# A two-layer GRU with a mixture of experts: which slots make all gates in one bank, where layer 0 is projected, the order of two waits, and the order of the last group's experts

## What was changed

`r_first` is false in slots 2, 7 and 12 of sixteen instead of 4 and 12. Layer 0's projection moves from slots 4 and 12 to slots 7 and 12. In `dve_h`, at step 8 of a chunk, the wait for `for_h` stands ahead of the wait for `pool`. In the last group all eight experts' up products and activations come first, into the `mixed` tile, and then all weighings and down products; the other groups keep their order.

```diff
--- before.py
+++ after.py
@@ -40,12 +40,12 @@
 def r_first(l, j):
 
 
-    return (j + LAG * l) % 8 != 4
+    return (j + LAG * l) % CH not in (2, 7, 12)
 
 
 def projection_pieces(l):
 
-    return {4: 0, 12: 1} if l == 0 else {0: 0, 1: 1}
+    return {7: 0, 12: 1} if l == 0 else {0: 0, 1: 1}
 
 
 def mixing_pieces():
@@ -415,9 +415,9 @@
 
             p, j = t // CH % 2, t % CH
             s = sets[l][p]
+            v.wait_ge(s["for_h"], 2 * (j + 1))
             if j == CH // 2:
                 v.wait_ge(s["pool"], 1)
-            v.wait_ge(s["for_h"], 2 * (j + 1))
             v.tensor_tensor_scan(step_cells(l, (j + 1) % CH, 0), factors[l][:, 2:], step_cells(l, j), 0.0, ALU.mult, ALU.add)\
                 .then_inc(s["h"], 1)
 
@@ -705,7 +705,7 @@
             def nonlinear(u):
                 kind, i = UNITS[u]
                 bank, done = ups[u % 2], f"up{u}_{1}{KT - 1}"
-                read = () if u < 2 else (last_hid(u - 2),)
+                read = () if u < 2 or kind == "e" and mix is mixtures[-1] else (last_hid(u - 2),)
                 if kind == "s":
 
                     mix.add("act", f"act{u}", (done,) + read, lambda act, col: act.activation(
@@ -720,7 +720,14 @@
                 else:
                     for m in range(KT) if LAST else (slice(0, KT),):
                         mix.add("act", f"act{u}_{m if LAST else KT - 1}", (done,) + read, lambda act, col, m=m: act.activation(
-                            act_t[u % 2][:, m], bank[:, m], ACT.Gelu))
+                            acted(u, m), bank[:, m], ACT.Gelu))
+
+            def acted(u, m):
+
+
+                if mix is not mixtures[-1]:
+                    return act_t[u % 2][:, m]
+                return mixed[:, m, TG * (u - SH):TG * (u - SH + 1)]
 
             def last_hid(u):
                 return f"hid{u}_{LAST}" if UNITS[u][0] == "s" else f"hid{u}_{KT - 1}{LAST}"
@@ -732,7 +739,7 @@
                     for m in range(KT):
                         for q in mix.pieces:
                             mix.add("dve", f"hid{u}_{m}{q}", (f"act{u}_{m if LAST else KT - 1}", f"down{u - 2}") + (("spread",) if i == m == q == 0 else ()),
-                                    lambda v, col, m=m, q=q: v.tensor_tensor(hid[u % 2][:, m, tokens(q)], act_t[u % 2][:, m, tokens(q)],
+                                    lambda v, col, m=m, q=q: v.tensor_tensor(hid[u % 2][:, m, tokens(q)], acted(u, m)[:, tokens(q)],
                                                                              c_all[:, i, tokens(q)], ALU.mult), even=u < len(UNITS) - 2)
 
             def down(u):
@@ -802,17 +809,25 @@
             down(SH - 2)
             down(SH - 1)
             mix.transfer("spread", "comb_t", 12)
-            for q in range(2):
-                up(SH + q)
-            for q in range(2):
-                nonlinear(SH + q)
-            for u in range(SH + 2, len(UNITS) + 2):
-                weigh(u - 2)
-                if SH + 2 <= u - 1 < len(UNITS):
-                    nonlinear(u - 1)
-                down(u - 2)
-                if u < len(UNITS):
+            if mix is mixtures[-1]:
+                for u in range(SH, len(UNITS)):
                     up(u)
+                    nonlinear(u)
+                for u in range(SH, len(UNITS)):
+                    weigh(u)
+                    down(u)
+            else:
+                for q in range(2):
+                    up(SH + q)
+                for q in range(2):
+                    nonlinear(SH + q)
+                for u in range(SH + 2, len(UNITS) + 2):
+                    weigh(u - 2)
+                    if SH + 2 <= u - 1 < len(UNITS):
+                        nonlinear(u - 1)
+                    down(u - 2)
+                    if u < len(UNITS):
+                        up(u)
             for m in range(KT):
                 for q in mix.pieces:
                     mix.add("dve", f"y{m}{q}", (f"down{len(UNITS) - 1}",), lambda v, col, m=m, q=q: v.scalar_tensor_tensor(
```

## The program it belongs to

```python
def gru_layer(x, Wih, Whh, bih, bhh):               # x: [B,T,256]
    xg = einsum('bti,gi->tbg', x, Wih) + bih
    def step(h, xt):
        hg = h @ Whh.T + bhh
        r = sigmoid(xr + hr); z = sigmoid(xz + hz)
        n = tanh(xn + r * hn)
        return (1 - z) * n + z * h
    ...
mixed = tanh(x @ W_in.T + b_in + ctx)
h1 = gru_layer(mixed, ...0); h2 = gru_layer(h1, ...1)
gate = sigmoid(ctx @ W_gate.T + b_gate)
x = x + (gate * h2 + h2) @ W_out.T + b_out
# mixture over N = 2048 tokens, D 256
shared = silu(x @ w1) * (x @ w3) @ w2               # hidden 512
s = sigmoid(concat(x, cond) @ router_W)             # 8 experts
combine = weights of the top 2 of s + router_bias, s_sel / sum(s_sel)
h = gelu(einsum('nc,ech->enh', x, W1e)); y = einsum('enh,ehc->enc', h, W2e)
x = x + (shared + einsum('ne,enc->nc', combine, y)) / 3
```

## Baseline

| | |
|---|---|
| median of three runs | 2190.52 us (2188.48 to 2190.92) |
| the profiled execution's own time | 2211.55 us |
| its span | 2209.8 us |
| TensorE busy | 2076.8 us (94%) |
| VectorE busy | 1843.8 us (83%) |
| ScalarE busy | 1202.8 us (54%) |
| GpSimd busy | 564.6 us (26%) |
| chain that ended last | PE 54%; DVE 29%; ACT 13%; issue 3% |
| matmuls of n and z or of all gates, L330 | 1367.9 us, 280 ns each |
| matmuls of r alone, L322 | 797.4 us, 225 ns each |

### One profiled run, no edit

The page is one execution under the profiler, slowest core; times in us unless marked ns, Lnnn a source line. Parts: engine busy times, 40 slices in busy tenths (PEclk is TensorE's granted clock), DMA queues, the critical chain, the costliest instruction groups (busy, mean ns, idle before and its releaser), DMA issues.

```text
span 2209.8 us, 163179 instructions
## 1 busy us (share of the span) xinstructions
PE 2076.8 (94%) x70480; PEld 1506.0 (68%) x70480; DVE 1843.8 (83%) x11225; ACT 1202.8 (54%) x6471; POOL 564.6 (26%) x2542
## 2 busy tenths in 40 slices
PE   6988899999999999999999999999999999999986
PEld 3666566677676776767666776667767866777765
DVE  4888889888888888888888888888888888888874
ACT  2555555555555555555555555555555555555541
POOL 1222232222322223222222223222232223222220
PEclk9999999999999999999999999999999999999999
DMA  5000000000000000000000000000000000000000
GB/s 216 5 4 5 5 5 5 24 5 5 9 5 24 5 5 10 5 24 5 10 5 24 5 5 10 5 24 5 5 9 24 5 10 5 5 21 9 5 17 18
DMA packets 10883, 32.83 MB, mean 15 GB/s; under 512 B 1368, under 2 KB 6832, under 8 KB 9136
## 3 DMA queue, kind: packets, MB, share of 16 engines
q1 hardware_dynamic: 10160, 22.38, 2.8%
HBM read 20.22 MB, written 2.16 MB: 10 GB/s over the span
## 4 chain that ended last, share of the span: by engine, by line
PE 54%; DVE 29%; ACT 13%; issue 3%; DMA 0%; SPq 0%; DVEq 0%; POOL 0%; POOLq 0%
PE bank L330 25%; PE bank L322 16%; PE bank L269 11%; DVE n_first L401 10%; DVE cells L421 8%; ACT factors L469 7%; ACT cells L473 5%; DVE r_pre L392 4%; DVE z_pre L402 4%; PE bank L303 3%; DVE bank L410 1%; DVE n_second L377 1%; DVE x L684 0%; PE bank L654 0%; DMA x_t<-in_x_t 0%
## 5 line engine op out<-in xcount | busy, mean ns | idle before, releaser
L330 PE MATMUL bank<-w_h,cells 128*22 128x128 f32 (+4 forms) x32768 | 1367.9, 280 | 23.7 <-DVE cells L421 14.6
L330 PEld LDWEIGHTS bank<-w_h,cells 128*22 128x22 f32 (+4 forms) x32768 | 861.2, 111 | 123.5 <-DVE cells L421 88.2
L322 PEld LDWEIGHTS bank<-w_h,cells 128*22 128x22 f32 (+4 forms) x28672 | 539.0, 113 | 528.6 <-DVE cells L421 499.7
L322 PE MATMUL bank<-w_h,cells 128*22 128x64 f32 (+4 forms) x28672 | 797.4, 225 | 88.1 <-DVE cells L421 67.2
L514 POOL TENSOR_SCALAR cells<-cells 128x4 f32<-128x4 f32 x2048 | 466.9, 228 | 1539.2 <-DVE cells L421 1538.2
L463 ACT ACTIVATE n_second<-r_pre 128x4 f32<-128x4 f32 x2048 | 426.3, 208 | 515.9 <-DVE r_pre L392 474.0
L469 ACT ACTIVATE factors<-z_pre 128x4 f32<-128x4 f32 x2048 | 429.5, 210 | 445.0 <-DVE z_pre L402 365.1
L401 DVE STREAM_TRANSPOSE n_first<-bank 128x64 f32<-128x64 f32 x2048 | 601.0, 293 | 41.5 <-PE bank L330 29.0
L421 DVE TENSOR_TENSOR_SCAN cells<-factors,cells 128x18 f32<-128x18 f32 x2048 | 396.6, 194 | 248.2 <-ACT cells L473 181.8
L392 DVE STREAM_TRANSPOSE r_pre<-bank 128x64 f32<-128x64 f32 x2048 | 481.3, 235 | 33.9 <-PE bank L322 23.9
L402 DVE STREAM_TRANSPOSE z_pre<-bank 128x64 f32<-128x64 f32 x2048 | 428.3, 209 | 0.0
(11 more groups left out here) (89 smaller groups left out, 558.5 us busy)
## 6 DMA issues: line engine op xcount, KB each, us to landing
c_all<-weights SPq DMA_DIRECT2D x6, 1024.0 KB
x_t<-in_x_t SPq DMA_DIRECT2D x4, 512.0 KB, 7.3
w_1e<-in_w_1e SPq DMA_DIRECT2D x1, 2048.0 KB
w_2e<-in_w_2e SPq DMA_DIRECT2D x1, 2048.0 KB
w_x<-in_w_x SPq DMA_DIRECT2D x2, 768.0 KB, 8.1
w_h<-in_w_h SPq DMA_DIRECT2D x2, 768.0 KB, 10.1
w<-in_w SPq DMA_DIRECT2D x3, 512.0 KB
out_y<-y SPq DMA_DIRECT2D x6, 256.0 KB, 2.6
```

What stands on the lines that cost most here:

```text
L322: mm = pe.matmul(r_sums[l][p][32 * g:32 * g + B * (j + 1)], state_tile(l, j, kt), w_h[l][:, kt, g, 2 * U:], start=False, stop=False, tile_ ...
L330: mm = pe.matmul(sums[l][p][32 * g:32 * g + B * (j + 1), 0:width], state_tile(l, j, kt), w_h[l][:, kt, g, 0:width], start=False, stop=Fals ...
```

## Measured

About level: a run takes 0.43% less time than it did.

The changed kernel takes 2180.97 us (median of four runs, 2178.9 to 2184.97); the kernel before, run beside it, takes 2190.72 us. The ratio is 0.9957, with a 95% interval of 0.9942 to 0.9972: about 9.5 us faster.

The account below looks back on a forecast made before the run. The prediction took each slot in the long middle to be bound by one layer's chain. Slots +6, waits -5 and last group -7.5 us summed to about -6.5 us, likeliest 2184 us, range 2172 to 2192.

Parts of the forecast that it names:

- A merged slot is bound by its longer chain: Long middle, layer 0: slot 4 gives back about 0.16 us, slot 7 loses about 0.17 us, slot 2 an estimated 0.12 us.
- The slots' part costs 6 us: Latency-bound part: the new merging and projection slots lose 0.13 us per sixteen slots over 48 chunks, 6 us.
- In the last quarter merging costs nothing: Last quarter, where mixture work fills TensorE: merged slots were expected to cost nothing.
- Swapping the waits gives 5 us: Step 8 of each layer and chunk: the swap removes 0.06 us 128 times, 7.7 us at most, 5 counted.
- The tail gives 7.5 us: Last group: six more experts' up products fill the gates' broadcast wait, down products end near 2199.5, 7.5 us saved.
- The sum: Whole kernel: 6 - 5 - 7.5, about -6.5 us, 2184 us; faster 0.68, within 0.2% 0.20, slower 0.12.
- The rival stated in the forecast: Swap gives nothing; merged slots 2 and 7 cost 16 us in the last quarter, against 7.5: 2199 us; slower 0.12.

## Review

### Why the forecast of the sum held and one of its terms did not

Forecast were 6.5 us less and about 2184 us; measured were about 9.5 us less and 2181 us. The largest part of the gain, and the main cause of the outcome being better than forecast, is the new slots: taken to cost 6 us, they gave 4.6 us when they alone were changed (ratio 0.9979, interval 0.9968 to 0.999), and what gave it is the supply of TensorE's instructions: TensorE stalled for 24.3 us then, against 30.5 to 35.7 us in three kernels with the old slots. The other two parts gave less by the clock than forecast: 3.5 us for the waits and 3 us for the last group, each alone. The three make 11 us. How the measured 9.5 us divide is not shown, as the unchanged kernel has no trace where it takes 2191 us; all parts were timed where it takes 2213 us.

Merging three slots in place of two takes 4,096 of TensorE's 140,960 matmuls and weight loads away, and TensorE then stalls less; a stall is idle time of its weight loads that no wait in the profile explains. Where the unchanged kernel takes 2213 us, the changed one takes 2195 us with 23.3 us of stalls; the changed one with slot 2 split again, 4,096 TensorE instructions more, takes 2206 us with 41.4 us; and the changed one with its up products in halves, 4,096 more at equal columns, takes 2237 us with 62.0 us. These steps of time go with the stalls, while the medians of the slots go the other way in the first and explain at most 6 us of the second.

What shows that it is the supply: queue 8, of the kind "instruction", moves 552 packets of 16,384 bytes in the kernel before and 536 in the changed one. 163,179 instructions in 9.04 + 1.40 MB of both instruction queues are 64 bytes each, so a packet holds 256 instructions; 140,960 / 256 is 550.6 and 136,864 / 256 is 534.6, so queue 8 carries TensorE's stream. The kernel with the halved up products has 86 gaps of over 0.25 us inside a group of loads, where no semaphore is waited for. The half in the middle of them ended 1.32 to 1.46 us after the end of a packet of queue 8 (median 1.39; 1.45 in the kernel before, 1.40 in the changed one run again), while packets come some 3.9 us apart. A chance distance would spread over all of that. Whether TensorE waits for the packet itself or for something else at the change from one block to the next is not separated; in the changed kernel run again the packets ahead of a stall took 1.20 us against 1.09 us for the others, by medians. The Trainium skill, page "Runtime: NRT & Kernel Launch", section "Instruction fetch mechanics", describes the same blocks of 16 KiB or 256 instructions, fetched by the sequencer's own queue; it also says that fetching is hidden because dispatch is slower than the refill. The measured stalls disagree for TensorE here, and the measurement decides.

Where the instructions stand counts as well as their number: five kernels with the same 140,960 stalled for 30.5, 35.6, 35.7, 41.4 and 62.0 us. Before, slots 13 to 3 and 5 to 11 were rows of seven split slots each, and slots 2, 3, 4 and 9 had means 0.07 to 0.11 us above their medians; with 7 and 12 alone merged, slots 4 and 5 of the row of ten split slots had the worst excess, 0.15 us. With 2, 7 and 12 merged the rows are four slots, or five, long and slots 3, 4 and 9 lie at most 0.04 us above. But where the unchanged kernel takes 2213 us, slots 5 and 7 then have 0.07 and 0.12 us, and the excess of all sixteen slots is 0.51 us a chunk against 0.55: in steps 160 to 800 it mostly moved. The gain that the traces show lies in the last quarter, where mixture work fills TensorE: from 1640 to 2150 us the stalls are 8.0 us with the slots alone and 6.4 in the changed kernel, against 14.1 in the unchanged one. That the row's length sets the stalls is a reading of these slots; no run varied it by itself.

Point by point:

- **A merged slot is bound by its longer chain.** Right, and under-sized in slot 2. The forecast took 0.12 us for slot 2, 0.17 for slot 7 and 0.16 back in slot 4; measured were 0.18, 0.19 and 0.18. It missed 0.04 us back in slot 3.
- **The slots' part costs 6 us.** Wrong, and this step failed: it priced a merge by its chain alone. With only the slots changed the kernel was 0.21% (4.6 us) faster, though its medians sum to 0.15 us more a chunk. The first three quarters of the steps leave room for a cost of up to 5 us: they took 1572.0 us against 1566.8, 1567.3 and 1572.3 in three kernels with the old slots. What the step left out is that a merged slot has 64 TensorE instructions fewer. The stalls could be seen in the profile before, as "issue" in the waits of the weight loads, 30.5 us; and the means of slots 2, 3, 4 and 9 stood 0.07 to 0.11 us above their medians.
- **In the last quarter merging costs nothing.** It gave time, which the sum put at nothing: with only the slots changed the last 256 steps took 539.6 us, 6 to 8 us less than in the three kernels with the old slots, and the stalls there were 8.0 us against 13.6 to 14.5. Part of it can be mixture work that moved with the projection; no run separates that.
- **Swapping the waits gives 5 us.** Right in mechanism and nearly in size: alone 0.16% (3.5 us, interval 0.9 to 6.0), slot 8 from 2.03 to 1.97 us and slot 12 from 2.21 to 2.16.
- **The tail gives 7.5 us.** Right in mechanism: from the first weighing to the last y 7.9 us instead of 15.3. The forecast's own figures, an end near 2199.5 where it was 2206.67, make 7.2 us; measured were 7.4. Part of the gain is TensorE's clock: before, it was granted 0.51 of full speed, the lower level of 1.2 GHz, from 2189 to 2196 us, and TensorE had stood idle from 2186.2 to 2191.9 us; with the up products in that wait it was granted 1.00 from 2168 to 2183 us. The timed gain of the tail alone was 3 us, with an interval from 0 to 6.4; in the first run of the changed kernel 2.6 us went back to gates that came later. Such late gates, 7.6 to 7.9 us of waiting instead of 5.0 to 5.3, were seen in three of five traces with the new order and in none of three with the old one, so the new order may cause them; that stays open.
- **The sum.** Forecast -6.5 us, measured about -9.5: that it came so near is in part luck, as the slots missed by some 10 us and the waits and the tail by 6 us the other way, by their timed gains alone. Where the unchanged kernel takes 2213 us the change is worth 0.82%, 18 us. By the traces there, the last 256 steps gave 9.2 us and the stretch behind the last state scan 7.2 us; why the whole gives more than the 11 us of its parts is not shown. The mean packet of instructions took 1.03 us in the changed kernel's first trace and 1.13 us in its second, which fits slower supply; why it is slower there is not settled.

The rival stated in the forecast, both chains delayed in the last quarter at 0.25 us a chunk and 2199 us in all, did not come about.

### What to carry to other kernels

Where TensorE works in many small matmuls, the number and the place of its instructions can be a cost of their own: look for "issue" among the waits of its weight loads, for gaps inside a group that waits for nothing, and for slots whose mean lies above their median. Fewer and wider matmuls in the dense stretches can pay even where each one lengthens the chain. Put the wait that ends last ahead of the one long fulfilled, and fill a known wait for data with work that doesn't need it.

### What was not expected of the hardware

- Splitting the up products' matmuls of mostly 256 columns in halves, at equal columns and with 4,096 more TensorE instructions, cost 42 us of 2195; taking away as many by merging slot 2 was worth about 10 us, the longer chain included.
- Of two waits on VectorE the order counts, although one had long been fulfilled: 0.06 us in layer 0's slot 8 and in the rows of layer 1's step 8, which comes 128 times in all for both layers.
- The unchanged kernel took 2191 us in one set of conditions and 2213 us in the other. The changed one took 2181 and 2195 us, at a granted clock of 0.999 to 1.0 in both; its spans lie 11.0 us apart and its stalls, 11.9 and 23.3 us, 11.4.
- The broadcast of the gates to 128 partitions left the first weighing idle for 5.0 to 7.9 us in five traces with the same last group.
